# Openings of the projection stage and of the mixing stage: waits part by part, low parts moved from GpSimd to VectorE, weights requested first

**Profile.** The page is one execution under the profiler, slowest core; times in us unless marked ns, Lnnn a source line. Parts: engine busy times, 40 slices in busy tenths (PEclk is TensorE's granted clock), DMA queues, the critical chain, the costliest instruction groups (busy, mean ns, idle before and its releaser), DMA issues. The chain is left out here.

```text
span 5185.3 us, 74776 instructions
## 1 busy us (share of the span) xinstructions
PE 4764.5 (92%) x23400; PEld 3557.9 (69%) x23400; DVE 4450.8 (86%) x7867; ACT 3595.7 (69%) x7598; POOL 2409.2 (46%) x1637
## 2 busy tenths in 40 slices
PE   7999899999999999699999799898989898898987
PEld 6888788888888888467776455565555555555655
DVE  4334499999999998599998799999999999999998
ACT  3333388888888887234343488898888888888887
POOL 1000000000000000334342488989898888989897
PEclk9999999999999999799999899999999999999999
DMA  5665533333333332334342444454544444444443
GB/s 187 214 214 194 159 91 98 97 88 94 98 94 88 97 97 71 127 120 144 126 158 86 120 131 152 138 152 131 154 126 147 143 145 145 145 145 143 149 138 122
DMA packets 471082, 682.57 MB, mean 132 GB/s; under 512 B 99873, under 2 KB 230945, under 8 KB 470690
## 3 DMA queue, kind: packets, MB, share of 16 engines
q1 hardware_dynamic: 470690, 677.79, 43.3%
HBM read 476.33 MB, written 201.33 MB: 131 GB/s over the span
## 5 line engine op out<-in xcount | busy, mean ns | idle before, releaser
L1798 PE MATMUL p_bank<-p_g_h,p_win 128*128 128x512 f32 (+1 forms) x3328 | 1419.9, 427 | 96.3 <-DVE p_total L1708 84.0
L1798 PE MATMUL p_bank<-p_g_l,p_win 128*128 128x512 f32 (+1 forms) x3328 | 1319.1, 396 | 0.0
L1537 POOL TENSOR_TENSOR p_total<-p_total,p_bent 128x512 f32<-128x512 f32 x800 | 1145.5, 1442 | 213.3 <-ACT p_bent L1602 213.3
L1798 PEld LDWEIGHTS p_bank<-p_g_h,p_win 128*128 128x128 f32 (+1 forms) x3328 | 631.8, 190 | 463.3 <-issue 278.6
L1527 POOL TENSOR_TENSOR p_g_l<-p_full,p_g_h 128x512 fp32r<-128x512 f32 (+1 forms) x416 | 710.4, 1708 | 88.4 <-ACT p_g_h L1569 75.4
L613 DVE TENSOR_REDUCE p_nmax<-p_score 128x1 f32<-128x1024 f32 x512 | 624.9, 1221 | 121.9 <-PE p_score L492 121.9
L430 POOL TENSOR_TENSOR p_res<-p_folded,p_rinv 128x256 f32<-128x256 f32 x128 | 78.7, 615 | 1387.4 <-DVE p_rinv L633 1386.5
L580 ACT ACTIVATE p_e_h<-p_turned 128x512 fp32r<-128x512 f32 x1024 | 556.8, 597 | 232.6 <-PE p_turned L504 232.4
L1798 PEld LDWEIGHTS p_bank<-p_g_l,p_win 128*128 128x128 f32 (+1 forms) x3328 | 634.8, 191 | 100.4
L620 DVE TENSOR_TENSOR p_e_l<-p_turned,p_e_h 128x512 fp32r<-128x512 f32 x1024 | 655.8, 682 | 11.1 <-ACT p_e_h L580 2.1
L570 ACT ACTIVATE p_expd<-p_score,p_nmax 128x1024 f32<-128x1024 f32 x512 | 574.4, 1122 | 10.7 <-DVE p_nmax L613 10.7
(11 more groups left out here) (189 smaller groups left out, 8169.7 us busy)
## 6 DMA issues: line engine op xcount, KB each, us to landing
p_win<-chosen SPq DMA_DIRECT2D x416, 256.0 KB, 2.9
p_win<-chosen SPq DMA_DIRECT2D x416, 192.0 KB, 3.2
p_f_win<-feat_rows SPq DMA_DIRECT2D x208, 256.0 KB, 3.8
p_f_win<-feat_rows SPq DMA_DIRECT2D x208, 192.0 KB, 4.2
p_x_tok<-in_x SPq DMA_DIRECT2D x16, 2048.0 KB, 9.6
qk_hi<-p_qk_out SPq DMA_DIRECT2D x64, 512.0 KB, 2.7
qk_lo<-p_qk_out SPq DMA_DIRECT2D x64, 512.0 KB, 3.6
v_split<-p_v_out SPq DMA_DIRECT2D x64, 512.0 KB, 3.2
```

Of the source, the lines that this page charges most:

```text
L1537: pool.tensor_tensor(row, row, bent[:, g, j - 1, :], ALU.add).then_inc(pool_added, 1)
L1798: ins = pe.matmul(bank[:, g, j, :], win[rows, v % 2, c, t * P:(t + 1) * P], gg[rows, v % 2, c, :], start=c == 0 and part == 0, stop=c == 1 ...
```

**Timings so far.**

| what | before |
|---|---|
| timed runs, median | 5188.4 us |
| the profiled execution: its own time, its span | 5187.07 us, 5185.3 us |
| TensorE busy in the span, mean granted clock | 92%, 0.983 |
| 0 to 45 us (opening of the projections): TensorE busy, granted clock | 14.68 us, 0.77 |
| 45 to 330 us (rest of the projections): TensorE busy of 285 us | 282.87 us |
| 2068 to 2127 us (opening of the mixing): TensorE busy, granted clock | 25.84 us, 0.73 |
| 2127 to 2800 us (rest of the mixing): TensorE busy of 673 us | 632.01 us |
| second half of the rows' low parts on VectorE (L305), start and length | 29.91 us, 2.48 us for four |
| high parts of the weights (L236) on ScalarE, start and length | 20.00 us, 5.59 us for four |
| load of the attention's rows in the mixing: issued, us to landing | 2072.31 us, 8.0 us |
| load of x in the mixing: issued, us to landing | 2075.50 us, 16.0 us |
| high parts of the attention's rows (L904), start and length | 2080.36 us, 3.90 us for four |
| high parts of w_out (L957), start and length | 2086.17 us, 2.19 us for four |
| adding the bias (L1003, VectorE) over the whole stage: shortest, median, longest | 673, 691, 692 ns |

**Computes.**

```python
x = x + _L0_conv_ref(_gn(x), ...)     # layer 0: attention
...
qkv = jnp.einsum('bhwc,cd->bhwd', x, w_qkv)            # projection stage, x already group-normalised
...                                                     # attention: softmax(q k) v
y = jnp.einsum('bhwa,am->bhwm', out, w_out) + b_out     # opening of the mixing stage
mean = jnp.mean(y, axis=(1, 2, 3), keepdims=True)
var = jnp.var(y, axis=(1, 2, 3), keepdims=True)
y = (y - mean) * jax.lax.rsqrt(var + GN_EPS)
return y * gamma + beta
...
x = x + _L1_conv_ref(_gn(x), ...)     # layer 1: similarities, choice of rows, convolution
```

**Modification.** In the projections, for the first image alone: TensorE waits before each of the 12 matmuls for the part that it reads (high weights, high rows, low rows, low weights) where it waited for all parts at the start; the low parts of the first half of the rows go from GpSimd to VectorE, between the first two and the last two low parts of the weights. In the mixing: w_out is requested before the first rows and has a semaphore of its own; ScalarE splits it ahead of the rows; VectorE makes the low parts of the first rows after those of the weights, and GpSimd none of them (it waits for them before it starts adding beta to x).

```diff
@@ -191,7 +191,7 @@
                                pattern=[[GROUP, P // GROUP], [0, GROUP]], channel_multiplier=-1).then_inc(consts, 1)
 
             def stage(s, b, last):
-                if s == SPLIT:
+                if s == SPLIT and b > 0:
                     for k in range(KC):
                         pool.wait_ge(hi_x, b * 2 * KC + k + 1)
                         pool.tensor_tensor(x_l[:, k, half(0)], x_ch[:, k, half(0)],
@@ -248,6 +248,12 @@
         @block.vector
         def _(dve):
             dve.sem_inc(lo_done, BANKS)
+
+            def weights_low(parts):
+                for k in parts:
+                    dve.wait_ge(w_high, k + 1)
+                    dve.tensor_tensor(w_l[:, k, :], w_raw[:, k, :], w_h[:, k, :].bitcast(F32),
+                                      ALU.subtract).then_inc(w_low, 1)
 
             def product(b, q):
 
@@ -295,10 +301,13 @@
                     dve.tensor_scalar(x_ch[:, k, :], x_ch[:, k, :], gm[:, k:k + 1], grstd[:, k:k + 1],
                                       ALU.subtract, ALU.mult).then_inc(normed, 1)
                 if s == NORM + KC and last is None:
+
+                    weights_low(range(KC // 2))
                     for k in range(KC):
-                        dve.wait_ge(w_high, k + 1)
-                        dve.tensor_tensor(w_l[:, k, :], w_raw[:, k, :], w_h[:, k, :].bitcast(F32),
-                                          ALU.subtract).then_inc(w_low, 1)
+                        dve.wait_ge(hi_x, k + 1)
+                        dve.tensor_tensor(x_l[:, k, half(0)], x_ch[:, k, half(0)],
+                                          x_h[:, k, half(0)].bitcast(F32), ALU.subtract).then_inc(lo_first, 1)
+                    weights_low(range(KC // 2, KC))
                 if s == TILES - 1:
                     for k in range(KC):
                         dve.wait_ge(hi_x, b * 2 * KC + KC + k + 1)
@@ -313,14 +322,22 @@
 
             def product(b, q):
                 bank = prod[:, q % BANKS, :]
-                if q == 0:
-                    pe.wait_ge(w_low, KC)
+                if q == 0 and b > 0:
                     pe.wait_ge(lo_first, b * KC + KC)
-                if q == 1:
+                if q == 1 and b > 0:
                     pe.wait_ge(lo_second, b * KC + KC)
                 pe.wait_ge(lo_done, b * TILES + q + 1)
                 for n, (w, xx) in enumerate(((w_h, x_h), (w_h, x_l), (w_l, x_h))):
                     for k in range(KC):
+                        if b == 0 and q < 2:
+
+                            if n == 0:
+                                pe.wait_ge(w_high, k + 1)
+                                pe.wait_ge(hi_x, q * KC + k + 1)
+                            if n == 1:
+                                pe.wait_ge((lo_first, lo_second)[q], k + 1)
+                            if n == 2:
+                                pe.wait_ge(w_low, k + 1)
                         flags = dict(start=(n == 0 and k == 0), stop=(n == 2 and k == KC - 1))
                         if q < 2 * QKT:
                             m, j = q // 2, q % 2
@@ -720,6 +737,7 @@
 
         consts = sem("consts")
         c_loaded = sem("c_loaded")
+        w_loaded = sem("w_loaded")
         w_high = sem("w_high")
         w_low = sem("w_low")
         o_loaded = sem("o_loaded")
@@ -815,8 +833,8 @@
                     sp.dma_start(feat_rows[bass.ds(c * N, N), :].rearrange("(t p) c -> p t c", p=P), y[:]
                                  ).then_inc(feat_stored, 16)
 
+            sp.dma_start(w_raw, w_out.rearrange("(k p) c -> p k c", p=P)).then_inc(w_loaded, 16)
             load_o(0)
-            sp.dma_start(w_raw, w_out.rearrange("(k p) c -> p k c", p=P)).then_inc(c_loaded, 16)
             for row, src in ((bias, b_out), (gam, gamma), (bet, beta)):
                 sp.dma_start(row[:], src.partition_broadcast(P)).then_inc(c_loaded, 16)
             with nc.allow_non_contiguous_dma("512 numbers of a diagonal, once"):
@@ -880,9 +898,9 @@
                                        equal[:, t % 2, :].rearrange("p (t m) -> p t m", m=M),
                                        ranks, ALU.mult).then_inc(rank_done, 1)
 
-            for k in range(KC):
-                low_part(0, k)
-            pool.wait_ge(c_loaded, 16 * 5)
+
+            pool.wait_ge(c_loaded, 16 * 4)
+            pool.wait_ge(o_low, KC)
             for b in ROUNDS:
                 c = b + 1
                 add_beta(c)
@@ -950,11 +968,12 @@
                     act.wait_ge(nrec_done, c + 1)
                     act.activation(work[:, t, :], y[:, t, :], ACT.Copy, scale=nrec[:, t:t + 1]).then_inc(unit, 1)
 
+            act.wait_ge(w_loaded, 16)
+            for k in range(KC):
+                act.activation(w_h[:, k, :], w_raw[:, k, :], ACT.Copy).then_inc(w_high, 1)
             for k in range(KC):
                 high_part(0, k)
-            act.wait_ge(c_loaded, 16 * 5)
-            for k in range(KC):
-                act.activation(w_h[:, k, :], w_raw[:, k, :], ACT.Copy).then_inc(w_high, 1)
+            act.wait_ge(c_loaded, 16 * 4)
             for b in ROUNDS:
                 c = b + 1
                 hot(b - 1, 3)
@@ -992,6 +1011,10 @@
                 dve.wait_ge(w_high, k + 1)
                 dve.tensor_tensor(w_l[:, k, :], w_raw[:, k, :], w_h[:, k, :].bitcast(F32),
                                   ALU.subtract).then_inc(w_low, 1)
+            for k in range(KC):
+                dve.wait_ge(o_high, k + 1)
+                dve.tensor_tensor(o_l[:, k, :], o_l[:, k, :].bitcast(F32), o_h[:, k, :].bitcast(F32),
+                                  ALU.subtract).then_inc(o_low, 1)
 
             def add_bias(c, t):
                 if inside(c):
@@ -1120,7 +1143,7 @@
                                       best[:, t % 2, :].unsqueeze(2).to_broadcast([P, T, M]),
                                       ALU.is_equal).then_inc(hot_done, 1)
 
-            dve.wait_ge(c_loaded, 16 * 5)
+            dve.wait_ge(c_loaded, 16 * 4)
             for b in ROUNDS:
                 c = b + 1
```

**Predicted.** The prediction took TensorE to set the pace after each opening, so earlier starts should reach the end: 7 us in the projections plus 8.6 in the mixing, together 15.6, of which 15 taken, giving 5173.4 us, range 5167 to 5181.

**After the run.** Run time stayed within half a per cent, down by 0.26%.

The changed kernel takes 5174.85 us (median of 8 runs, 5172.51 to 5177.91), the kernel before 5187.4 us (median of 8 runs, 5184.48 to 5194.12). The kernel became faster by 12.6 us between the medians, or 0.24%. The ratio of the means of these runs is 0.9974, with a 95% interval of 0.9964 to 0.9985, which leaves room for a gain of 8 to 19 us. The profiled execution of after took 5175.53 us, and its span is 5173.8 us against 5185.3 us.

What follows compares the result with a forecast made beforehand.

Steps and rivals of the forecast that it cites:

- The step that TensorE's lead in the projections is kept: Projections: TensorE sets the pace after the opening, busy 282.87 of the next 285 us, so an earlier start should reach the end.
- The step that counted 7 us for the projections: Projections' opening: TensorE's second tile ends near 36.2 us plus up to 1.5 us, where before it ended near 44.1 us.
- The mis-sized term: Projections' opening: up to 1.5 us added because TensorE's first matmuls, 2.05 us for four, show the low clock.
- The mixing step: Mixing's opening: weights requested first are split long before the rows; high and low row parts end near 2088.8 us, 8.6 us earlier.
- The two causes that the forecast named: Mixing's opening: low weights started only after the last small load, at 2086.83 us, and took 10.48 us beside GpSimd's splits.
- The strongest way to a slower kernel: Mixing: GpSimd's beta additions stretch eight bias additions by 2.2 us each, losing 17.6 us, about 5191 us; chance of slower 0.04.
- The step by which 15 of 15.6 us reach the end: Whole kernel: both openings together gain 15.6 us, of which 15 were taken, giving 5173.4 us.

**Why the prediction was right, and where it missed.**

The main cause of the measured 12.6 us is that TensorE starts earlier in the two places where it had nothing else to do, and that the stages behind keep most of that lead. In the traces of before and after, its third tile of the projections starts 24.34 and 16.13 us after ScalarE began to split the weights (8.2 us), and its first product of the mixing 25.10 and 16.44 us after the stage's first load (8.7 us). The time forecast was 5173.4 us (5167 to 5181), measured were 5174.85 us. The time came out closer than the gain: the forecast took 15 us from 5188.4 us, the median of three runs, while eight runs of the kernel before give 5187.4 us and a gain of 12.6 us. Of the 2.4 us by which the gain was missed, the base hides 1.0, and that is luck. The two gains at TensorE were 16.9 us together, where 7 and 8.6 had been forecast, and this made up for part of what was lost behind them.

The step that TensorE's lead in the projections is kept held. The lead at the third tile was 7.31 us, at the last product of the stage 7.27 us and at the first load of the mixing 7.31 us. With the changed projections alone the kernel took 5181.25 us against 5189.5 us (ratio 0.9987, 0.9978 to 0.9996), and TensorE began the mixing 25.09 us after its first load, as before.

The step that counted 7 us for the projections was too small: 8.2 us. The forecast put the start of the third tile at 36.2 us, when the last low rows have been made and used, plus up to 1.5 us for the low clock. The first part held: the tile started at 37.03 us, in an execution where the stage's splits had begun 0.90 us later than in the one before, so 36.1 us on the forecast's count. The mis-sized term is the one for the low clock: at the third tile it cost nothing that can be seen. TensorE did run slowly at first. Its first runs of four matmuls took 2.33 us (ScalarE's high rows, 0.53 us each, hold these back too) and 1.91 us, against 1.09 us in the second tile. But it then had to wait for VectorE's last low weight until 33.36 us, and in the second tile for the low rows of the second half, the last until 35.77 us. From 33 us on the granted clock was 1.00. With TensorE's waits put back whole, so that it waited for nothing once it had begun, the slow start did count: the first tile took 5.05 us and the second 2.73 us.

The forecast also took GpSimd's 10.99 us for four low rows as it stood and did not ask why they were late. Instructions of one line in the kernel before (shortest, median and longest in ns):

```profile
L197 POOL TENSOR_TENSOR p_x_l<-p_x_ch,p_x_h x4: 1257/1257/7332, 26.2 to 35.9; 128x512 fp32r<-128x512 f32 x4
L305 DVE TENSOR_TENSOR p_x_l<-p_x_ch,p_x_h x4: 678/678/680, 29.9 to 31.7; 128x512 fp32r<-128x512 f32 x4
```

Three of the four took 1.26 us. The first is recorded with 7.33 us, from 26.19 to 33.52 us, and VectorE's own low parts ended at 29.91 + 2.48 = 32.39 us, 1.13 us before it: the one instruction is longer by 6.1 us and ends one ordinary length after VectorE's last one, so GpSimd stood still until VectorE had no more such work. (What the profile tells of lengths on GpSimd is rough; with these rows given back to GpSimd in the changed kernel the four took 11.01 us again.)

The mixing step, by which TensorE starts 8.6 us earlier because the weights come first and VectorE is not held up, held in mechanism and in size: 8.66 us measured. The weights landed 5.4 us after their issue and were split before the rows arrived; the rows landed 10.1 us after theirs, at 2075.5 us, that is 10.5 us after the stage's first load (the forecast took 10.7 from the third megabyte of the kernel before). The two causes that the forecast named could be separated. With the loads in the old order and the low rows on VectorE, the four low weights took 2.50 us in place of 10.48, which shows that the 8 us were contention with GpSimd; TensorE began at 21.43 us. With the weights first and the low rows on GpSimd it began at 21.21 us. Only both together gave 16.44 us. One reading in this step was too narrow: the forecast had the low weights made beside GpSimd's splits, but these ended at 2091.28 us, and from 2091.61 us on GpSimd was adding beta to x. The low weights were held back by both.

Row of the kernel before for these low weights:

```profile
L993 DVE TENSOR_TENSOR p_w_l<-p_work,p_w_h x4: 2248/2822/2823, 2086.8 to 2094.5; 128x512 fp32r<-128x512 f32 x4
```

Here VectorE was the one that waited: three of four parts took 2.82 us in place of 0.6 us, 2.2 us more each, about the length of one GpSimd part (2.35 us). The Trainium skill, "SBUF — State Buffer", section "Who interferes with whom", states that a VectorE instruction with two SBUF inputs contends with a GpSimd instruction that reads SBUF. It states too, in the section "SBUF: two separate sides", that whichever starts first holds the shared ports for its whole instruction while the other fully blocks. The trace agrees that the loser is blocked, with 10.48 against 2.50 us; in the projections GpSimd was held not for one instruction but through a row of them, for 6 us.

The strongest way to a slower kernel was that GpSimd's additions of beta, now beside VectorE's first tiles, stretch the eight bias additions by 2.2 us each. It did not happen: the additions of beta ran from 2084.45 to 2093.90 us, and the three bias additions that began beside them, at 2087.01, 2089.83 and 2092.63 us, took 0.69 us each, as everywhere. The same additions of beta had held up the low weights in the kernel before. The difference that the rows show is that the bias addition reads one of its operands from PSUM and the low weights both from SBUF; that this is the reason was not tested. The reason given for doubting the rival, that the longest bias addition in the whole stage had taken 692 ns, was enough.

The step by which 15 of 15.6 us reach the end came out too high. TensorE began the mixing 15.97 us earlier, and the end of the profiled execution came 11.5 us earlier; the medians say 12.6 us, with an interval of 8 to 19 us that does not exclude 15. The trace shows three losses. The first is part of the change and was overlooked: ScalarE's table load for the square root stood in the gap ahead of the stage's statistics (2088.37 us before) and now comes behind the wait for them, at 2110.82 us, 1.28 us long, on the path. With the old order of ScalarE's splits and of its wait for the small loads it went back to 2078.25 us. The first image was stored only 14.26 us earlier, but the second 15.51 us earlier, so that most of this was given back within an image. The second loss is the largest and is not tied to the change: two drops of the granted clock to its lower level cost 3.05 us between the second and the last image, and none of the seven other traces shows them, three with the same mixing among them. A last 1.0 us was lost behind the last stored image. From there to the end, mostly the convolution, the eight traces take 2409.2 to 2417.3 us for the same work, the kernel before the least of all. That spread is as large as the gain of one opening. Part of it sits in single images: from one fetch of an image's middle rows to the next the convolution takes 281.2 to 281.9 us, up to the last image, but in three of the traces one or two images took 283.7 to 285.8 us. What makes it is open, and with one trace of the kernel before it is also open whether a little of an earlier opening is given back there.

**What to carry to other kernels.**

The opening of a stage is the place where TensorE has no earlier work to hide behind: list what its first product needs, in order of need, and request, split and wait in that order, part by part. Do all that together, since half of it moves the wait to the next late part: here 3.7 and 3.9 us for the halves and 8.7 for both, 4.1 and 1.55 us for the halves and 8.2 for both. Where GpSimd has been given a task to relieve VectorE, look at the longest of its instructions beside their median (7.33 against 1.26 us here); a mean of 2.75 us hides that it was standing still.

**What the runs showed of the hardware.**

- VectorE and GpSimd, both with two SBUF inputs, do not share the time evenly. In the projections VectorE ran at its own length (0.68 us a part) and GpSimd's first instruction lasted 7.33 us, until VectorE was done. In the mixing VectorE's instruction lasted 2.82 us beside GpSimd and 0.6 us without it, while GpSimd was held up little: its four low parts of 128x1024, partly beside VectorE, took 9.71 us, and 9.24 us with VectorE idle. Who started first differs between the two; that this decides was not tested.
- ScalarE's table load took 1.28 us. The Trainium skill, "ScalarE: Activation LUTs", section "What ACT_TABLE_LOAD costs", states about 1283 ns for it, and the trace agrees. Whether it counts depends on which side of a wait it lands: with the wait for the small loads behind ScalarE's last split it came after the next wait too (2110.82 us), with that wait ahead of the split it ran right behind the split (2078.25 us).
- The granted clock can fall to its lower level inside the steady part of the mixing, in one execution, and not in another with the same busy time at the same place (1.15 and 1.13 us of 2 ahead of the fall, 1.17 and 1.12 us where the clock stayed at 1.00); each fall cost about 1.5 us.
